# Allocating the large SBUF buffers ahead of the small ones in a decoder layer on eight cores

**Profiler page.** The page is one execution under the profiler, slowest core; times in us unless marked ns, Lnnn a source line. Parts: engine busy times, 40 slices in busy tenths (PEclk is TensorE's granted clock), DMA queues, the critical chain, the costliest instruction groups (busy, mean ns, idle before and its releaser), DMA issues.

```text
span 224.2 us, 4345 instructions; the slowest of 8 cores (223.5 to 224.2 us)
## 1 busy us (share of the span) xinstructions
PE 216.4 (97%) x1114; PEld 181.1 (81%) x1114; DVE 144.2 (64%) x324; ACT 121.3 (54%) x275; POOL 137.4 (61%) x146
## 2 busy tenths in 40 slices
PE   7699999999999999999999999999999999998995
PEld 5488888888887888888888888888888888676884
DVE  1774866565698685647575757474747477468473
ACT  2436757474708665656665656575656555155110
POOL 1446496867567789796969696868697924010500
PEclk9999999999999999999999999999999999999999
DMA  5944416675909060605060606060601010000002
GB/s 143 272 147 143 143 6 145 187 194 184 258 13 261 8 190 0 187 9 182 8 182 3 187 1 187 1 192 4 183 8 41 8 42 0 0 0 3 1 4 94
DMA packets 7609, 21.42 MB, mean 96 GB/s; under 512 B 1632, under 2 KB 2016, under 8 KB 7456
## 3 DMA queue, kind: packets, MB, share of 16 engines
q1 hardware_dynamic: 7296, 21.13, 32.7%
q10 hardware_dynamic: 288, 0.00, 0.1%
HBM read 20.61 MB, written 0.52 MB: 94 GB/s over the span
## 4 chain that ended last, share of the span: by engine, by line
PE 87%; DVE 5%; issue 2%; ACT 2%; DMA 2%; POOL 1%; DVEq 0%; ACTq 0%; POOLq 0%
PE score_ps L467 18%; PE k_ps L440 6%; PE k_ps L438 6%; PE k_ps L439 6%; PE q_ps L438 6%; PE q_ps L440 6%; PE q_ps L439 6%; PE out_ps L440 3%; PE out_ps L438 3%; PE out_ps L439 3%; PE vc_ps L439 3%; PE vc_ps L438 3%; PE vc_ps L440 3%; DMA x_rows<-in_x 2%; PE k_ps L461 1%
## 5 line engine op out<-in xcount | busy, mean ns | idle before, releaser
L362 POOL TENSOR_TENSOR w_sp<-w_raw,w_sp 128x512 fp32r<-128x512 f32 x47 | 62.7, 1339 | 7.6 <-ACT w_sp L718 4.7
L895 DVE TENSOR_REDUCE negm<-score_ps 128x1 f32<-128x512 f32 x63 | 42.9, 689 | 35.0 <-PE score_ps L467 34.5
L752 ACT ACTIVATE E<-score_ps,negm 128x512 f32<-128x512 f32 x63 | 43.2, 689 | 28.2 <-DVE negm L895 28.0
L467 PE MATMUL score_ps<-qk 128*128 128x512 f32 x189 | 48.6, 392 | 0.3 <-ACT E L752 0.3
L467 PEld LDWEIGHTS score_ps<-qk 128*128 128x128 f32 x189 | 34.3, 188 | 7.3 <-issue 0.9
L718 ACT ACTIVATE w_sp<-w_raw 128x512 fp32r<-128x512 f32 x48 | 30.0, 624 | 3.8 <-DMA w_raw<-in_w_first 3.7
L914 DVE SCALAR_TENSOR_TENSOR acc<-E,rz,acc 128x256 f32<-128x256 f32 x45 | 26.7, 592 | 8.2 <-DVE rz L902 8.2
L359 POOL TENSOR_TENSOR acc_sp<-acc,ones 128x256 fp32r<-128x256 f32 x15 | 9.2, 613 | 27.7 <-DVE acc L914 27.7
L438 PE MATMUL q_ps<-xT,w_sp 128*128 128x512 f32 x60 | 23.7, 395 | 0.0
L440 PE MATMUL q_ps<-xT,w_sp 128*128 128x512 f32 x60 | 23.5, 391 | 0.0
L439 PE MATMUL q_ps<-xT,w_sp 128*128 128x512 f32 x60 | 23.4, 390 | 0.0
(11 more groups left out here) (212 smaller groups left out, 423.5 us busy)
## 6 DMA issues: line engine op xcount, KB each, us to landing
w_raw<-in_wqkv SPq DMA_DIRECT2D x15, 768.0 KB, 5.9
wo_raw<-in_wo SPq DMA_DIRECT2D x16, 256.0 KB, 3.5
x_rows<-in_x SPq DMA_DIRECT2D x4, 256.0 KB, 4.7
W_raw<-in_WT SPq DMA_DIRECT2D x1, 1024.0 KB, 8.5
w_raw<-in_w_first SPq DMA_DIRECT2D x3, 256.0 KB, 6.5
xaw_raw<-in_xaw SPq DMA_DIRECT2D x1, 640.0 KB, 6.5
BT_raw<-in_BT SPq DMA_DIRECT2D x1, 512.0 KB, 6.0
bias_b<-in_bias SPq DMA_DIRECT2D x1, 256.0 KB, 4.5
```

The lines of the kernel that those rows point to most:

```text
L362: return nc.gpsimd.tensor_tensor(dst, src, hi.bitcast(fp32), ALU.subtract)
L467: return nc.tensor.matmul(score_bank(h, t)[:, :], qk[:, h % 2, 0, fq, t * P:(t + 1) * P], qk[:, h % 2, 1, fk, :], start=start, stop=stop)
L752: nc.scalar.activation(E[:, h % 2, t], score_bank(h, t)[:, :], ACT.Exp, bias=negm[:, h % 2, t:t + 1], accum_out=zsum[:, h % 2, t:t + 1])\
L895: nc.vector.tensor_reduce(negm[:, h % 2, t:t + 1], score_bank(h, t)[:, :], AX.X, ALU.max, negate=True).then_inc(max_ready, 1)
```

**Starting point.**

| | before |
|---|---|
| median of three runs | 226.2 us (225.87 to 227.34) |
| profiled execution | 225.83 us |
| span of its slowest core | 224.2 us |
| PE busy | 216.4 us (97%) x1114 |
| PEld (weight loads) busy | 181.1 us (81%) x1114 |
| DVE busy | 144.2 us (64%) |
| ACT busy | 121.3 us (54%) |
| POOL busy | 137.4 us (61%) |
| granted TensorE clock | 0.998 to 1.0 on all cores |

**Computes.**

```python
x = x + attn(layernorm(x), w_qkv, w_o)            # 16 heads, D_HEAD 128, softmax(q k^T / sqrt(128)) v, then w_o
x = x + xattn(layernorm(x), ctx, mask)            # softmax over 64 memory tokens, read out of the same tokens
x = x + ffn(layernorm(x), W, bias, router, A, B)  # x W^T + bias + top-2 of 16 experts of rank 16
# as written, the attention's last einsum sums the probabilities over the queries:
values = jnp.einsum('bhqk,bhkd->bhkd', probs, v)  # value k times the column sum k of the probabilities
```

**Patch.** The buffers are allocated in another order. Those whose size in a partition is a multiple of 256 bytes come first, the small ones behind them. Before, small buffers (`warm`, `touched`, then `negm`, `zsum`, `rz`, then the statistics and so on) stood between the large ones. Sizes, instructions, waits and transfers are unchanged.

```diff
--- before.py
+++ after.py
@@ -61,31 +61,50 @@
 
         x_rows = sb("x_rows", [P, NT, D])
         norm_buf = sb("norm_buf", [P, NT, D])
-        warm = sb("warm", [P, 1])
-        touched = sb("touched", [P, 2, 2])
         xT = sb("xT", [P, 2, NK, SQ], f32r)
         ident = sb("ident", [P, P])
         ones = sb("ones", [P, P], f32r)
-
-
         w_raw = sb("w_raw", [P, 2, 3, NK * DH])
         w_sp = sb("w_sp", [P, 2, 2, 3, NK * DH], f32r)
         wo_raw = sb("wo_raw", [P, 2, D])
         wo_sp = sb("wo_sp", [P, 2, 2, D], f32r)
-
-
         qk = sb("qk", [P, 2, 2, 2, SQ], f32r)
         E = sb("E", [P, 2, NT, SQ])
-        negm = sb("negm", [P, 2, NT])
-        zsum = sb("zsum", [P, 2, NT])
-        rz = sb("rz", [P, 2, NT])
         acc = sb("acc", [P, 2, OWN])
         acc_sp = sb("acc_sp", [P, 2, OWN], f32r)
         v_sb = sb("v_sb", [P, 2, OWN])
         val = sb("val", [P, OWN])
         val_sp = sb("val_sp", [P, 2, OWN], f32r)
-
-
+        squares = sb("squares", [P, NTO, D])
+        mem = sb("mem", [M, D])
+        mem_sp = sb("mem_sp", [M, 2, D], f32r)
+        memT = sb("memT", [P, NK, M])
+        mask_f = sb("mask_f", [P, M])
+        pen = sb("pen", [P, M])
+        mem_e = sb("mem_e", [P, NTO, M])
+        eT_sp = sb("eT_sp", [M, 2, OWN], f32r)
+        W_raw = sb("W_raw", [P, NK, D])
+        xaw_raw = sb("xaw_raw", [P, NK, XW])
+        BT_raw = sb("BT_raw", [P, NA, D])
+        W_sp = sb("W_sp", [P, 2, NK, D], f32r)
+        xaw_sp = sb("xaw_sp", [P, 2, NK, XW], f32r)
+        BT_sp = sb("BT_sp", [P, 2, NA, D], f32r)
+        bias_b = sb("bias_b", [P, D])
+        rstd_row = sb("rstd_row", [RH, OWN])
+        z = sb("z", [RH, OWN])
+        half_z = sb("half_z", [RH, OWN])
+        tanh_z = sb("tanh_z", [RH, OWN])
+        hT = sb("hT", [RH + 1, OWN])
+        coeff = sb("coeff", [P, NTO, ER])
+        xaT = sb("xaT", [P, NA * OWN])
+        wxT = sb("wxT", [P, NA * OWN])
+        wxT_sp = sb("wxT_sp", [P, 2, NA * OWN], f32r)
+
+        warm = sb("warm", [P, 1])
+        touched = sb("touched", [P, 2, 2])
+        negm = sb("negm", [P, 2, NT])
+        zsum = sb("zsum", [P, 2, NT])
+        rz = sb("rz", [P, 2, NT])
         bn = sb("bn", [P, NT, 6])
         mv = sb("mv", [P, NT, 2])
         rstd = sb("rstd", [P, NT])
@@ -94,43 +113,19 @@
         rowsum = sb("rowsum", [P, 2, NTO])
         negmean = sb("negmean", [P, 2])
         sumsq = sb("sumsq", [P, 2, NTO])
-        squares = sb("squares", [P, NTO, D])
-
-
-        mem = sb("mem", [M, D])
-        mem_sp = sb("mem_sp", [M, 2, D], f32r)
-        memT = sb("memT", [P, NK, M])
         mask_raw = sb("mask_raw", [P, M], A_mask.dtype)
-        mask_f = sb("mask_f", [P, M])
-        pen = sb("pen", [P, M])
         valid = sb("valid", [P, 1])
         mem_scale = sb("mem_scale", [P, NTO])
         mem_max = sb("mem_max", [P, NTO])
         mem_bias = sb("mem_bias", [P, NTO])
-        mem_e = sb("mem_e", [P, NTO, M])
         mem_z = sb("mem_z", [P, NTO])
         mem_rz = sb("mem_rz", [P, NTO])
-        eT_sp = sb("eT_sp", [M, 2, OWN], f32r)
-
-
-        W_raw = sb("W_raw", [P, NK, D])
-        xaw_raw = sb("xaw_raw", [P, NK, XW])
-        BT_raw = sb("BT_raw", [P, NA, D])
-        W_sp = sb("W_sp", [P, 2, NK, D], f32r)
-        xaw_sp = sb("xaw_sp", [P, 2, NK, XW], f32r)
-        BT_sp = sb("BT_sp", [P, 2, NA, D], f32r)
         rw2T = sb("rw2T", [RH + 1, NE])
-        bias_b = sb("bias_b", [P, D])
         rb1 = sb("rb1", [RH, 1])
         half_rb1 = sb("half_rb1", [RH, 1])
         rb2_b = sb("rb2_b", [P, NE])
         gates_b = sb("gates_b", [P, NE])
         iota = sb("iota", [P, NE])
-        rstd_row = sb("rstd_row", [RH, OWN])
-        z = sb("z", [RH, OWN])
-        half_z = sb("half_z", [RH, OWN])
-        tanh_z = sb("tanh_z", [RH, OWN])
-        hT = sb("hT", [RH + 1, OWN])
         top = sb("top", [P, NTO, 8])
         top_at = sb("top_at", [P, NTO, 8], u32)
         total = sb("total", [P, NTO])
@@ -138,10 +133,6 @@
         p_first = sb("p_first", [P, NTO])
         second = sb("second", [P, NTO, NE])
         both = sb("both", [P, NTO, NE])
-        coeff = sb("coeff", [P, NTO, ER])
-        xaT = sb("xaT", [P, NA * OWN])
-        wxT = sb("wxT", [P, NA * OWN])
-        wxT_sp = sb("wxT_sp", [P, 2, NA * OWN], f32r)
 
         centred = norm_buf[:, 0:NTO]
         y_out = norm_buf[:, NTO:2 * NTO]
```

**Outcome.** Run time stayed within half a per cent, down by 0.32%.

| | before | changed |
|---|---|---|
| median | 226.34 us (22 runs) | 225.62 us (22 runs) |
| ratio | | 0.9968, 95% interval 0.9956 to 0.998 |
| PE busy | 216.4 us | 216.5 us |
| round of 56 matmuls in the heads (below) | 11.344 us | 11.290 us |

The change gains 0.7 us, 0.3%. In some runs of every kernel here one or more cores show a granted clock of 0.988 to 0.992 and the run is some 0.5 to 1 us longer, and a few take 230 to 253 us, with granted clocks down to 0.82, and are left out of every ratio. So beside the medians of the time stands the median core span: the median over the runs of the median span of the eight cores.

A forecast was written before the change was run, and what follows sets the result against it. TensorE was taken to bound the kernel, with only matmul pace changing. Output projection, tail and column sums give at most 0.8 us; half, 0.4 us, off 226.2 us gives 225.8 us, range 224.6 to 227.4.

The forecast's parts named there:

- TensorE sets the end and only its pace can change: Whole kernel: TensorE holds 87% of the chain, head rounds run without a wait, so only the matmul pace can change.
- The slow pace of the output projection comes from disagreeing remainders: Output projection, val_sp against wo_sp: if differing remainders slow it, about 0.0055 us on each of 90 matmuls returns, 0.5 us.
- The column sums, about 0.15 us: Column sums in the heads: the change gives back about as little as the tail's 0.15 us.
- I expect half, 0.4 us: Total gain: half of at most 0.8 us, since Q runs at 0.230 us with agreeing remainders, suggesting another cause.
- The whole bound of 0.8 us: Most the change could give back: 0.5 us output projection, 0.15 us tail, about as little on the column sums.
- 0.15 us from the tail: Tail, W_sp against xT: some 0.005 us back on each of about 35 wide and narrow matmuls.
- The way to a slower end: Common remainder zero makes weight and moving-data reads meet: roughly 560 matmuls lose 0.003 us each, about 228 us; slower over 1%: 0.11.
- The forecast that K, Q and the scores would keep their pace: Projections and scores in the heads: remainders agree before and after the change, so their pace should stay.

**Why the prediction was right, and what it mis-sized.**

The main cause of the measured 0.7 us (226.34 to 225.62 us, ratio 0.9968, 0.9956 to 0.998) is that the output projection's two operands, val_sp and wo_sp, and the column sums' two, acc_sp and ones, now start at the same remainder of 256 bytes as one another and as the other operands. Before, it was 32 against 192. A wide matmul (512 columns) of the output projection starts 0.2267 us after the one before it, where it took 0.2333. A round, the 56 matmuls of one head in the software pipeline, takes 11.290 us instead of 11.344; for fifteen heads that is an estimate of 0.8 us. Q, K and V below are the matmuls of the three projections, multiplying w_sp and xT.

Four runs show it from both sides. The measure is the round, and beside it the median core span, the median over the runs of the median span of the eight cores. With the kernel before and only `negm`, `zsum` and `rz` moved behind val_sp, the round took 11.291 us and the median core span fell from 224.2 to 223.5 us; the medians of the times, 226.86 against 226.60 us, show no gain. With the changed kernel and only the five buffers from acc to val_sp moved by 64, 128 or 160 bytes, the output projection went back to 0.2333 us in all three, and the rounds to 11.351, 11.341 and 11.334 us. The two of them that were timed more than once took 226.35 and 226.40 us, beside 226.07 us for the kernel before.

Point by point:

- **TensorE sets the end and only its pace can change: right for the heads.** PE holds 87% of the chain in both, the instructions are the same, and the head rounds carry the whole gain. The rounds are not quite without a wait: the fourth score matmul behind Q starts 264 ns after the third before the change and 269 ns with it, where its neighbours take 227.
- **The slow pace of the output projection comes from disagreeing remainders: right, and fully.** The prediction priced it at 0.5 us for 90 matmuls, from 0.233 us against the 0.2275 us of the K projection. Over thirteen rounds it went from 233.5 to 226.7 ns a matmul, 41 ns a round and about 0.6 us in all.
- **The column sums, about 0.15 us: right.** They gave 10 ns a round, 0.15 us for fifteen.
- **"I expect half, 0.4 us": this is the term that was mis-sized.** I halved it because Q ran at 0.230 us with agreeing operands, and took that as a sign of another cause in the output projection too. It is a hangover: the wide matmuls behind narrow ones (256 columns) need about five starts to come back to 226.7 ns. In the changed kernel the scores behind V take 233.4, 235.9, 228.4, 232.3 and 230.9 ns and the Q matmuls behind the column sums 233.3, 235.7, 228.4, 232.0 and 230.7 ns. Nothing of that sits in the output projection, which follows the wide K matmuls.
- **The whole bound of 0.8 us would have come closer to the 0.72 us, but partly by luck.** It held 0.15 us of the tail, the matmuls behind the last head, that didn't come, and it left out three terms. Before the change Q had been paying for the column sums too: its first matmul fell from 242.1 ns to 233.3, and all twelve together by 15 ns a round, 0.22 us for fifteen. Against that the narrow V matmuls lost 9 ns a round and the wait in the scores grew by 5. V's own operands agreed before and after, so its change is a hangover as well, and it came with the three small buffers alone moved. Q's share isn't fully explained: with the five buffers 160 bytes on, which is the old distance, the first Q matmul took 228.6 ns and the round 11.334 us, 10 ns less than before.
- **0.15 us from the tail: this step failed.** The part from the first matmul of the feed-forward layer's dense product to the end took 17.47 us before and 17.53 us with the change. Two things were left out. First, the wide matmuls of the dense product run while VectorE computes the routing coefficients for which the next transposes wait. The first seven distances between wide starts fell from 233.5 to 229.2 ns, 0.03 us together, but from the router's first matmul to the first transpose it is 3.11 us with any placement tried, also with xT alone moved by 64 bytes, where these distances are 233.4 ns. Second, agreement is no gain for the narrow matmuls once they run steadily: the last twelve of the dense product took 117.9 ns each before, 120.0 ns with the change, and 113.3 ns with xT alone moved by 64 bytes.
- **The way to a slower end, that one common remainder makes reads meet more often: it didn't come.** The common remainder is 128 and not zero as I took it to be, and its value doesn't matter among those tried: with everything 32 bytes further on, at 160, the round was 11.291 us and the median core span 223.35 us, the changed kernel's own.

The forecast that K, Q and the scores would keep their pace held for K; Q gained from the column sums ahead of it. They are not immune: with xT alone moved by 64 bytes, Q went from 228.9 to 233.3 ns a matmul, K from 226.8 to 229.2, and the median core span was 224.98 us, 1.6 us above that of the changed kernel.

The Trainium skill, "TensorE: Matmul & The Clock Gate", section "Wait — 56ns, not 53.3ns?", measures bf16 matmuls of 512 columns at 215.7 ns from start to start, columns / 2.4 GHz plus a fixed 2.5 ns. The traces here, with float32r operands and a granted clock of 1.0, don't agree: the best steady distance is 226.7 ns for 512 columns and 113.3 ns for 256, so it grows with the columns and is 6% above columns / 2.4 GHz in both.

Left open: why disagreeing operands slow the wide matmuls, and which two have to agree. One hint is that weight loads run beside the stream of the matmul ahead; PEld of the changed kernel, core 3, loads the next weights from the moment a matmul starts:

```profile
104.96 0.19 PEld L430 LDWEIGHTS out_ps<-wo_sp,val_sp 128*128 128x128 f32 x1
105.19 0.19 PEld L431 LDWEIGHTS out_ps<-wo_sp,val_sp 128*128 128x128 f32 x1
```

With the five buffers 160 bytes on, already the last K matmul, whose own operands agree and beside which the first val_sp weights are loaded, took 236.6 ns instead of 226.8; with 64 bytes it took 225.8. So it isn't settled whether val_sp must agree with wo_sp, with the operands of the matmuls around it, or with both. The distance alone isn't enough either: Q and K, the same two buffers at the same 64 bytes, took 233.3 and 229.2 ns.

The period is not above 256 bytes as far as one distance shows. In the three kernels with the five buffers moved, the pads add up to 256 bytes, so W_sp and xT of the tail lie 256 bytes further apart than in the changed kernel. Their narrow matmuls ran at the same 120.0 ns and their wide ones at 229.6 to 229.9 ns against 229.2, where disagreement gives 233.4. Nor is it as small as 64 or 128 bytes.

**What to carry to other kernels.**

Where TensorE runs back to back with float32r matmuls of 512 columns, keep the starts of stationary and moving operands at one remainder of 256 bytes; a few small buffers between large ones are enough to break it. Here it was worth 6.8 ns, 3%, of each matmul of the output projection, and 4.4 and 2.4 ns of the Q and K matmuls when those were made to disagree. Count the wide matmuls whose operands disagree first: 90 of them made most of 0.3% of the time. Where the matmuls have 256 columns, measure before moving anything, as disagreement made long rows of them up to 6.7 ns faster here. Read the pace from start times and place by place in the loop; group means of duration hid it. Don't take an excess in one stage as a cause in another before seeing what runs just ahead of each, and don't book a faster stretch of TensorE behind which it waits for another engine.

**What the runs showed of the hardware that was not expected.**

- The value of the common remainder is without effect (128, 160 and 192 gave rounds of 11.290, 11.291 and 11.291 us for the heads); only agreement counts, and distances of 64, 128 and 160 bytes cost nearly the same, 6.1 to 6.4 ns per wide matmul of the output projection.
- On narrow matmuls in a long row agreement has the opposite sign: V ran at a steady 120.0 ns with agreeing operands and at 117.5 to 118.3 ns with xT 64 bytes off, and the last twelve narrow matmuls of the dense product at 120.0 and 113.3 ns. The two narrow column sums behind wide scores are the other way: 113.2 and 119.1 ns with agreeing operands, 120.0 and 122.3 in the kernel before.
- The pace has a memory of several matmuls: after a narrow stretch wide matmuls take 233, 236, 228, 232 and 231 ns before they settle at 226.7.
